# Expert results written home by scattered stores, stacked operands stored once per part, and stores issued by GpSimd in a four-layer transformer kernel

**Trace summary.** The page is one execution under the profiler, slowest core; times in us unless marked ns, Lnnn a source line. Parts: engine busy times, 40 slices in busy tenths (PEclk is TensorE's granted clock), DMA queues, the critical chain, the costliest instruction groups (busy, mean ns, idle before and its releaser), DMA issues. The chain is left out here.

```text
span 2099.9 us, 27763 instructions
## 1 busy us (share of the span) xinstructions
PE 1774.2 (84%) x9270; PEld 1159.2 (55%) x9270; DVE 1502.8 (72%) x2508; ACT 894.8 (43%) x1972; POOL 330.8 (16%) x580
## 2 busy tenths in 40 slices
PE   6999999959889899899933689986996878648998
PEld 5344444348768766566622434445784656537786
DVE  4899999776656546665635479996444999976676
ACT  2577877845424233233312266775334222113321
POOL 1100000040301342100055100004022000014001
PEclk9799999979989899999965799998997998866999
DMA  6121111010000371212121442111000011111000
GB/s 200 61 75 32 39 38 35 12 61 18 1 8 1 131 310 53 71 57 67 46 65 48 146 166 61 58 41 44 17 1 6 6 18 20 18 23 59 6 16 21
DMA packets 95758, 113.25 MB, mean 54 GB/s; under 512 B 43905, under 2 KB 65921, under 8 KB 93698
## 3 DMA queue, kind: packets, MB, share of 16 engines
q1 hardware_dynamic: 91234, 98.69, 14.8%
q0 software_dynamic: 4384, 12.78, 1.9%
HBM read 70.18 MB, written 41.25 MB: 53 GB/s over the span
## 5 line engine op out<-in xcount | busy, mean ns | idle before, releaser
L616 DVE TENSOR_REDUCE l_MX_s<-l0a_SM 128x2 f32<-128x1024 f32 x256 | 303.8, 1221 | 20.9 <-PE l0a_SM L605 20.4
L682 ACT ACTIVATE l0a_PT<-l0a_ST 128x512 f32<-128x512 f32 x512 | 271.5, 602 | 92.4 <-PE l0a_ST L674 92.2
L1772 PE MATMUL l3a_sc<-l3a_PRD_s,ident 128*128 128x256 f32 x512 | 138.7, 438 | 43.5 <-DVE l3a_PRD_s L1826 43.5
L616 DVE TENSOR_REDUCE l2x_MX_s<-l2a_SM 128x2 f32<-128x1024 f32 x128 | 150.7, 1221 | 32.9 <-PE l2a_SM L605 32.8
L682 ACT ACTIVATE l2a_PT<-l2a_ST 128x512 f32<-128x512 f32 x256 | 137.6, 599 | 66.6 <-PE l2a_ST L674 66.0
L1772 PEld LDWEIGHTS l3a_sc<-l3a_PRD_s,ident 128*128 128x128 f32 x512 | 113.1, 224 | 66.3 <-DVE l3a_PRD_s L1826 46.9
L674 PE MATMUL l0a_ST<-l_QA_s,l_KA_s 50*128 50x512 f32 x512 | 146.4, 435 | 0.7 <-ACT l0a_PT L682 0.7
L695 PE MATMUL l0a_PV<-l0a_PT,l_VA_s 128*32 128x512 f32 x1024 | 138.1, 611 | 3.0 <-ACT l0a_PT L682 0.4
L605 PE MATMUL l0a_SM<-l_KA_s,l_QA_s 48*128 48x512 f32 x512 | 135.7, 492 | 5.6 <-DVE l_MX_s L616 4.5
L1383 PE MATMUL l1e_UG<-l1e_wall_s,l1e_XTb_s 128*128 x312 | 140.3, 592 | 0.0
L1476 DVE TENSOR_TENSOR l1e_H_s<-l1e_SU_s,l1e_UG 128x512 f32<-128x512 f32 x55 | 37.8, 688 | 123.6 <-PE l1e_UG L1383 123.6
(11 more groups left out here) (482 smaller groups left out, 4335.9 us busy)
## 6 DMA issues: line engine op xcount, KB each, us to landing
l1e_wall_s<-l_w SPq DMA_DIRECT2D x8, 1536.0 KB, 19.9
l_QA_s<-l_Qs SPq DMA_DIRECT2D x64, 96.0 KB, 2.3
l_KA_s<-l_Ks SPq DMA_DIRECT2D x128, 48.0 KB
l2x_QA_s<-l_Qs SPq DMA_DIRECT2D x64, 96.0 KB, 2.5
l2x_KA_s<-l_Ks SPq DMA_DIRECT2D x64, 96.0 KB, 2.5
l_gathered<-l1e_zero_s SPq DMA_DIRECT2D x1, 4992.0 KB, 18.2
l1e_Xg_s<-l_gathered SPq DMA_DIRECT2D x39, 128.0 KB, 2.1
l_results<-l1e_Yb_s SPq DMA_DIRECT2D x39, 128.0 KB, 1.7
```

What stands on the lines that cost most here:

```text
L616: e.tensor_reduce(to, SM[:, number["max", u, i] % 2], AXX, ALU.max).then_inc(mx_done, 1)
L682: e.activation(PT[:, (u * NS + s) % 4, a, :], ST[:, n % 3, :], ACT.Exp).then_inc(exp_done, 1)
L1772: mm = e.matmul(sc_ps[:, t % 2, 0:H * H], core.ident[:], PRD[:, t % 2, d, :], start=(d == 0), stop=(d == HD - 1))
```

**Timings so far.**

| what | before |
|---|---|
| time, median of 3 runs | 2102.24 us (2101.28 to 2104.08) |
| the profiled execution's own time | 2101.11 us |
| its span in the trace | 2099.9 us |
| TensorE busy (matmul) | 1774.2 us, 84% |
| VectorE busy | 1502.8 us, 72% |
| ScalarE busy | 894.8 us, 43% |
| GpSimd busy | 330.8 us, 16% |
| DMA queue of the hardware | 91234 packets, 98.69 MB |
| DMA queue that GpSimd feeds | 4384 packets, 12.78 MB |

**Reference program.**

```python
x = _layernorm(x + _L0_attn_ref(x, ...))
x = _layernorm(x + _L0_ffn_ref(x, ...))
x = _layernorm(x + _L1_attn_ref(x, ...))
x = _layernorm(x + _L1_ffn_ref(x, ...))
x = _layernorm(x + _L2_attn_ref(x, ...))     # 16 heads of 16 channels
...
def _L1_ffn_ref(x, gate_w, base_gate_up, base_down, expert_gate_up, expert_down):
    H, I, E, K = (256, 512, 8, 2)
    base_y = _silu_mul(x @ base_gate_up) @ base_down
    xf = x.reshape(-1, h)
    probs = softmax(xf @ gate_w, axis=-1)
    w, idx = top_k(probs, K)
    w = w / w.sum(axis=-1, keepdims=True)
    comb = zeros((n, n_exp)).at[arange(n)[:, None], idx].add(w)
    for e in range(n_exp):
        y = _silu_mul(xf @ expert_gate_up[e]) @ expert_down[e]
        out = out + comb[:, e:e + 1] * y
    return out.reshape(b, s, h) + base_y
...
def _L2_attn_ref(query, key, value, Wqkv, Wproj, bproj):
    attn = softmax(einsum('gqd,gkd->gqk', q, k) * norm, axis=-1)
    ctx = einsum('gqk,gkd->gqd', attn, v)
    ...
```

**Patch.** Three things are done. Each block's results go to DRAM by an indirect store to the row of (choice, token) from which they came, so that the combine stage reads them with plain loads, two tiles at a time; the row numbers are written into an owner map of 4,992 words (GpSimd, 32 indirect stores), read back by SyncE in one transfer, and rows of padding go to rows behind the real ones. The loads and stores of the decoded weights move from GpSimd to SyncE, and the result buffer has four parts. In layer 2 (one head to a stack) queries and keys are stored once per part, and a unit loads the high part twice. The operand stores of batches 1 to 3 in both attentions are issued by GpSimd.

```diff
@@ -350,13 +350,13 @@
                     e.wait_ge(ahead.set, ahead.n_set)
                     for u in range(4):
                         ahead.load(e, u)
+            @block.gpsimd
+            def _(e):
+                if ahead is not None:
+                    ahead.prepare(e)
                     e.wait_ge(fm_lo, 2 * len(tiles))
                     ahead.store(e, 1)
-            @block.gpsimd
-            def _(e):
-                if ahead is not None:
-                    ahead.prepare(e)
             @block.scalar
             def _(e):
@@ -462,12 +462,12 @@
         self.made = big.sem("made")
         self.set = big.sem("set")
         self.n_set = 2 * self.hg + 2
-        self.q_count = 16 * 2
-        self.k_count = 16 * 2 * self.hg
+        self.q_count = 16 * 2 if self.hg == 2 else 16 * 6
+        self.k_count = 16 * 4
         self.MX = big.sb("MX", [P, 2, 4, P])
         self.VA = big.sb("VA", [P, 4, TPB, 32 if heads == 4 else 64])
-        self.stacked = [big.sem(f"stacked{b}") for b in range(B)]
-        self.n_stacked = 16 * 3 * (2 + (1 if self.hg == 2 else 2))
+        self.stacked = [big.sem("stacked0")] + [big.kept_sem(f"stacked{b}") for b in range(1, B)]
+        self.n_stacked = 16 * 3 * 3 if self.hg == 2 else 16 * 2 * 4
         self.zeroed = big.sem("zeroed")
     def prepare(self, e):
@@ -511,7 +511,11 @@
                     continue
                 rows, at = (64, b) if tiles is self.k and self.hg == 2 else (P, i)
                 heads = rows // self.hd
-                for n, part in enumerate((0, 0, 1) if tiles is self.q else (0, 1, 0)):
+                if self.hg == 1:
+                    parts = (0, 1)
+                else:
+                    parts = (0, 0, 1) if tiles is self.q else (0, 1, 0)
+                for n, part in enumerate(parts):
                     e.dma_start(to[heads * at:heads * at + heads, n],
                                 tiles[part][0:rows, at, :].bitcast(F32)).then_inc(self.stacked[b], 16)
@@ -521,11 +525,18 @@
         span = ROWS // self.hg
         for j in range(2):
             at, head = GROUP * j, self.hg * (2 * u + j)
+            if self.hg == 1:
+                q_to, k_to = self.QA[:, u % 4, :].bitcast(F32), self.KA[:, u % 4, 0, :].bitcast(F32)
+                for n, part in enumerate((0, 0, 1)):
+                    e.dma_start(q_to[at + 16 * n:at + 16 * n + 16], self.Qs[head, part]).then_inc(self.q_in[u % 4], 16)
+                e.dma_start(k_to[at:at + 32], self.Ks[head].rearrange("n x s -> (n x) s")).then_inc(self.k_in[u % 4], 16)
+                e.dma_start(k_to[at + 32:at + 48], self.Ks[head, 0]).then_inc(self.k_in[u % 4], 16)
+                continue
             e.dma_start(self.QA[at:at + ROWS, u % 4, :].bitcast(F32),
                         self.Qs[head:head + self.hg].rearrange("a n x s -> (a n x) s")).then_inc(self.q_in[u % 4], 16)
             for v in range(self.hg):
                 e.dma_start(self.KA[at + span * v:at + span * (v + 1), u % 4, v, :].bitcast(F32),
-                            self.Ks[u if self.hg == 2 else head].rearrange("n x s -> (n x) s")).then_inc(self.k_in[u % 4], 16)
+                            self.Ks[u].rearrange("n x s -> (n x) s")).then_inc(self.k_in[u % 4], 16)
 def attention_phase(core, tag, ops, V, O, heads, hd, o_at, residual_bias, next_raw):
@@ -707,14 +718,14 @@
                 for u in range(4, NU):
                     need(e, st_ready, (u - 3) * n_st)
                     ops.load(e, u)
-                    if u in (5, 8):
-                        ops.store(e, 2 if u == 5 else 3)
             @block.gpsimd
             def _(e):
                 for u in range(NU):
                     i, r = divmod(u, 4)
                     need(e, pv_step, (u - 3) * NS)
+                    if u in (5, 8):
+                        ops.store(e, 2 if u == 5 else 3)
                     if G == 4:
                         e.tensor_copy(VA[:, u % 4, :, 0:hd], V[:, i, :, r * hd:(r + 1) * hd]).then_inc(va_ready, 1)
                     else:
...
-        Yb = ph.sb("Yb", [P, 2, D])
+        Yb = ph.sb("Yb", [P, 4, D])
+        ids = ph.sb("ids", [P, 2 * NT], I32)
+        goes = ph.sb("goes", [P, N_BLK], I32)
...
@@ -1306,6 +1323,16 @@
                                 core.arrays[name][:, a - at_col:b - at_col]).then_inc(piece_in[n % 2], 16)
                 at_col += cols
+        def store_piece(e, n):
+            e.wait_ge(lk, LK_OPS * (n + 1))
+            e.dma_start(core.arrays[looked_up][:, n * LW:(n + 1) * LW], piece[n % 2]).then_inc(piece_out[n % 2], 16)
+        def reload_piece(e, n):
+            e.wait_ge(piece_out[n % 2], 16 * (n // 2))
+            load_piece(e, n)
         def loads_until(n):
             starts = [0]
@@ -1322,23 +1349,32 @@
                 e.dma_start(gathered.rearrange("(b p) c -> p b c", p=P),
                             zero[:].unsqueeze(1).broadcast_to([P, N_BLK, D])).then_inc(zeroed, 16)
                 e.dma_start(lut[:], core.arrays[table].partition_broadcast(P)).then_inc(lut_in, 16)
+                for n in range(2):
+                    load_piece(e, n)
+                e.dma_start(ids[:], core.arrays["l1_ids"]).then_inc(ids_in, 16)
+                e.dma_start(owner, core.arrays["l1_dump"]).then_inc(blank_in, 16)
                 for x in range(N_EXP):
                     e.dma_start(wall[:, x * E_COLS:(x + 1) * E_COLS], src_w[x]).then_inc(wall_in, 16)
+                store_piece(e, 0)
+                reload_piece(e, 2)
                 e.wait_ge(scattered, 16 * 2 * NT)
-                for b in range(N_BLK + 5):
-                    if b < N_BLK:
-                        need(e, tx_ready, b - 3)
-                        e.dma_start(Xg[:, b % 4, :], gathered[b * P:(b + 1) * P, :]).then_inc(xg_in[b % 4], 16)
-                    if b == 4:
+                stores = {8: 1, 14: 2, 20: 3, 26: 4, 31: 5, 37: 6}
+                for b in range(N_BLK):
+                    need(e, tx_ready, b - 3)
+                    e.dma_start(Xg[:, b % 4, :], gathered[b * P:(b + 1) * P, :]).then_inc(xg_in[b % 4], 16)
+                    if b == 6:
+                        e.wait_ge(marked, 16 * 2 * NT)
+                        e.dma_start(goes[:], owner.rearrange("(b p) o -> p (b o)", p=P), allow_slow_non_contiguous=True).then_inc(goes_in, 16)
                         e.wait_ge(y_ready, NT)
                         core.load_raw(e, next_raw)
                         core.load_bias(e, next_bias)
-                    if b >= 5:
-                        n = NT + b - 5
-                        e.wait_ge(y_done, n + 1)
-                        e.dma_start(results[(b - 5) * P:(b - 4) * P, :], Yb[:, n % 2, :]).then_inc(y_stored[n % 2], 16)
+                    if b in stores:
+                        store_piece(e, stores[b])
+                    if b - 1 in stores and stores[b - 1] + 2 < N_PIECE:
+                        reload_piece(e, stores[b - 1] + 2)
+                store_piece(e, N_PIECE - 1)
                 for i in range(2):
-                    e.wait_ge(y_stored[i], 16 * len(range(NT + (NT + i) % 2, N_ALL, 2)))
+                    e.wait_ge(piece_out[i], 16 * (N_PIECE // 2))
             @block.gpsimd
             def _(e):
@@ -1347,25 +1383,29 @@
                 e.wait_ge(tri_set, 1)
                 e.affine_select(out=upper[:], in_=ones[:], compare_op=ALU.is_gt, fill=0.0,
                                 base=0, pattern=[[1, P]], channel_multiplier=-1).then_inc(tri_set, 1)
-                for n in range(2):
-                    load_piece(e, n)
                 e.wait_ge(zeroed, 16)
                 e.wait_ge(slots_done, 2)
                 for t in range(NT):
                     for j in range(2):
                         e.indirect_dma_start(out=gathered, out_offset=bass.IndirectOffsetOnAxis(ap=slots[:, j, t:t + 1], axis=0),
                                              in_=core.X[:, t, :], in_offset=None).then_inc(scattered, 16)
+                e.wait_ge(ids_in, 16)
+                e.wait_ge(blank_in, 16)
+                for t in range(NT):
+                    for j in range(2):
+                        e.indirect_dma_start(out=owner, out_offset=bass.IndirectOffsetOnAxis(ap=slots[:, j, t:t + 1], axis=0),
+                                             in_=ids[:, j * NT + t:j * NT + t + 1], in_offset=None).then_inc(marked, 16)
                 e.wait_ge(scattered, 16 * 2 * NT)
                 e.wait_ge(y_done, NT)
                 e.tensor_tensor(core.X[:], core.X[:], own[:], ALU.add).then_inc(own_added, 1)
-                for n in range(N_PIECE):
-                    e.wait_ge(lk, LK_OPS * (n + 1))
-                    e.dma_start(core.arrays[looked_up][:, n * LW:(n + 1) * LW], piece[n % 2]).then_inc(piece_out[n % 2], 16)
-                    if n + 2 < N_PIECE:
-                        e.wait_ge(piece_out[n % 2], 16 * (n // 2 + 1))
-                        load_piece(e, n + 2)
-                for i in range(2):
```

(56 more changed lines are left out.)

**Estimate beforehand.** It took TensorE to pace the experts' stage and VectorE the new combine stage. Its terms, -21 (combine) + 4 + 1 (experts) - 2 (attention) = -18 us, gave 2084 us, between 2068 and 2097.

**Outcome.** Change in run time: -1.8%.

The changed kernel takes 2065.35 us (median of 4 runs, 2063.72 to 2068.01) where the kernel before took 2102.39 us (2101.28 to 2104.08): a ratio of 0.9824, with a 95% interval of 0.9807 to 0.9841, or 37.0 us less. The profiled execution took 2062.5 us in its span.

What follows compares the result with a forecast made beforehand.

Steps and rivals of the forecast that it cites:

- 21 us less in the combine stage: Combine stage: plain loads replace GpSimd's gathers, VectorE then sets the pace, about 42 us in place of about 63 us.
- 5 us more in the experts' stage: Experts' stage, paced by TensorE: 4 us of stall from the map's read, 1 us for a later last scatter.
- 2 us less in layer 2's attention: Layer 2's attention: ten loads a unit, 4.2 us, fit in about 7 us; stores on GpSimd free SyncE at the start.
- hold up the token tiles for 4 us: Experts' stage: the map's 4,992 words, about 17 us on the gathered tokens' queue, stall it 4 us.
- the last scatter land 1 us late: End of the experts' stage: the last scatter lands later than a plain store, costing 1 us.
- The way in which it could have ended slower: Experts' stage: 32 us of marks and 17 us of map both stall TensorE, about 2130 us; slower by over 0.2%: 0.07.

**Why the prediction was wrong, and where it was right.**

The prediction was a sum: 21 us less in the combine stage, 5 us more in the experts' stage, 2 us less in layer 2's attention, 18 us less in all, with a range from 2068 to 2097 us. Measured were 37.0 us less, 2065.35 us. The direction and the place of the largest term were right. Two terms were too small on the same side: the combine stage by 7.5 us and layer 2's attention by 7.8 us. Either miss alone would have left the kernel at about 2076 us, inside the range; together, with the experts' stage 2.2 us cheaper than forecast, they took it out. The step that failed in its mechanism is that of layer 2, where TensorE's waits for loads were put at nothing; in the combine stage the mechanism was right and the size was off. The three terms as measured make -35.5 us; the other 1.5 us lie outside the places that the prediction named and are not shown to come from the change.

**The main cause of the measured gain is that GpSimd no longer issues gathers in the combine stage.** A kernel with only the combine stage changed, which leaves out the gather by token and combines rows in block order, took 2068.72 us against 2102.21 us, and its trace was 28.6 us shorter from the end of layer 1's attention to layer 2's first projection matmul. The counter-test settles which property of the gathers cost: with two gathers a tile issued by GpSimd again into a buffer that nobody reads, while VectorE's rows still came by plain loads, the changed kernel went from 2065.35 back to 2092.79 us, VectorE idled 20.1 us for GpSimd's reciprocal root again (20.0 us before, 0.8 us after), and the stage took 56.7 us between its first and last transposes (56.9 us before, 31.1 us after). GpSimd's time to issue held up the small computations that VectorE waits for; the landing of the gathered rows did not set the pace: of the 15.4 us that VectorE idled ahead of its first sums before, 12.7 us were one wait ahead of the stage's first tile.

**The combine term was forecast as -21 us and came out as -28.5 us,** 25.8 us between the stage's first and last transposes and 2.7 us in the handover behind them. The prediction took VectorE's busy time from the trace before, 34.3 us for four kinds of instruction, and added the aggregation and some handovers, about 42 us. From VectorE's first sum to the end of its last norm it measured 61.5 us before and 34.4 us after, against about 63 and 42 us in the prediction. Two things were missed. First, the norm's own time was not a constant: its median was 820 ns before and 382 ns after. These lines of the combine stage before show why (start us, us, what):

```profile
1122.31 0.57 POOL L210 TENSOR_TENSOR l1c_rstd_s<-l1c_ve_s,l1c_half_s 128x1 f32<-128x1 f32 x1
1122.87 0.71 POOL L257 TENSOR_TENSOR XT_lo<-l1c_xf_s,XT_hi 128x256 fp32r<-128x256 f32 x1
1122.92 0.82 DVE L232 TENSOR_SCALAR X<-l1c_R_s,l1c_mv_s,l1c_rstd_s 128x256 f32<-128x256 f32 x1 [1.51 <-POOL l1c_rstd_s L210]
```

After, two tiles at the end of the stage:

```profile
1103.01 0.72 POOL L257 TENSOR_TENSOR XT_lo<-l1c_xf_s,XT_hi 128x256 fp32r<-128x256 f32 x1
...
1103.72 0.38 DVE L232 TENSOR_SCALAR X<-l1c_R_s,l1c_mv_s,l1c_rstd_s 128x256 f32<-128x256 f32 x1
...
1104.80 1.55 POOL L257 TENSOR_TENSOR XT_lo<-l1c_xf_s,XT_hi 128x256 fp32r<-128x256 f32 x2
1104.87 0.81 DVE L232 TENSOR_SCALAR X<-l1c_R_s,l1c_mv_s,l1c_rstd_s 128x256 f32<-128x256 f32 x1 [0.76 <-POOL l1c_rstd_s L210]
```

Before, the norm waited for the reciprocal root, and so it began just as GpSimd went on to its subtraction, and took 0.82 us beside it. After, the root is ready early and the norm begins when the subtraction is over: 0.38 us. Only the last tile still shows the old pairing, and there the norm takes 0.81 us again. Over the stage this is 11.9 - 6.5 = 5.4 us. The Trainium skill's page "SBUF — State Buffer", section "Who interferes with whom", states that VectorE in some modes and GpSimd share one pair of ports and that the second to start is blocked; the trace agrees in so far as the norm that starts 0.05 us behind the subtraction takes 0.44 us longer than one that starts clear of it. It does not show a block over the whole subtraction: the norm ended 0.16 us after it, and takes 0.38 us alone. In which mode the norm runs no trace here says. Second, the projection behind the stage began 5.4 us in place of 8.1 us after the last transposes; with the idle gathers back it was 8.1 us again. Besides, the handovers came out smaller than allowed for: the four kinds of instruction took 28.8 us after, and the whole 34.4 us.

**The experts' stage was forecast to pay 5 us, by a mechanism that didn't occur, and paid 2.8 us by another.** The prediction had the read of the owner map, 17 us of transfers by its estimate, hold up the token tiles for 4 us, and the last scatter land 1 us late. GpSimd had the map 5.7 us after it was issued, and TensorE waited for a token tile once, 1.1 us. What was lost instead lies at the stage's end, where GpSimd writes the last results with an indirect store: 12.1 us pass between the last result copy and GpSimd's next work, 2.5 us before; with plain stores in place of the scatter it was 3.4 us. Against it, the loop itself ran faster, as these waits of TensorE show (us in total, times, longest), before:

```profile
PE l1e_TH L1391 <- DVE l1e_H_s L1476: 6.6, 1, 6.6
```

and after:

```profile
PE l1e_TH L1431 <- DVE l1e_H_s L1516: 1.1, 1, 1.1
PE l1e_TX L1446 <- DMA l1e_Xg_s<-l_gathered: 1.1, 1, 1.1
```

Before, VectorE was held through GpSimd's addition of the base result and then had to wait for the next piece of indices, which GpSimd could reload only after that addition:

```profile
835.54 9.32 DVE L1587 TENSOR_TENSOR raw<-l1e_total_s,raw 128x536 f32<-128x536 f32 x1
849.87 0.44 DVE L1574 CAST l1e_idx_s<-raw 128x536 f32<-128x536 int32 x1 [5.00 <-DMA raw<-l_up]
850.22 0.68 DVE L1476 TENSOR_TENSOR l1e_H_s<-l1e_SU_s,l1e_UG 128x512 f32<-128x512 f32 x1
```

The first of these instructions takes 0.71 us elsewhere, and GpSimd's addition ran from 835.45 to 844.29 us; the wait of 5.00 us is for the reload. TensorE's twelve matmuls right behind that wait also took 4.5 us, where they take 2.5 us elsewhere. With the reloads on SyncE the first delay stays (9.63 us for one instruction), the second is gone, and the last result copy comes 339.6 us after the transposes of layer 1 in place of 345.8 us. No run moved the reloads alone; in the kernel with only the combine stage changed, where GpSimd still reloads, the wait of 6.6 us stayed.

**Layer 2's attention was forecast at -2 us and gave -9.8 us; this is the step that failed.** It said that ten loads of 418 ns make "4.2 us in a unit of about 7 us (225 us for 32), so it fits", and took 2 us off for the stage's start. It did not ask what the loads queue behind. Before, SyncE also issued 24 stores of later batches among the loads, at 0.6 to 1.9 us each, and TensorE's matmuls waited 6.4 us for loads, once behind each group of twelve. TensorE's waits for the queries (us in total, times, longest), before and after:

```profile
PE l2a_SM L605 <- DMA l2x_QA_s<-l_Qs: 6.4, 2, 3.5
...
PE l2a_SM L616 <- DMA l2x_QA_s<-l_Qs: 2.6, 2, 1.4
```

That is 3.8 us which the prediction had at nothing. The start, which it had at 2 us, moved by about 4 us: the attention began 50.6 us after the first projection matmul before and 46.5 us after. With nothing but the later batches' stores moved to GpSimd the kernel took 2091.48 us against 2100.53 us, 9.1 us less, and no wait for a load was left. With nothing but each part stored once and the high part loaded twice it took 2098.68 us, a ratio of 0.999 (0.998 to 1.0). On top of the moved stores this brought no gain that can be told from the spread: layer 2's projection and attention took 282.8 to 285.2 us in three traces with both and 285.7 us in the one with the moved stores alone.

**The way in which it could have ended slower** (the 32 indirect stores that write the owner map, the marks, and the map's read both holding up TensorE in full) didn't occur: the marks ran from 795.0 to 838.1 us, while TensorE shows no wait for them; behind the map's read it waited 1.1 us at most.

**What to carry to other kernels.**

In this kernel a gather kept GpSimd busy for 1.0 us, with 0.3 us to the next, and every small computation behind it in GpSimd's program waited too. Where such a computation feeds the critical engine, move the indirection to a stage in which that engine has time, and load plainly where it has not. When the stage's pace-setter is taken away, do not carry over the durations of the other engines' instructions, as some were long only because of the pairing that the old order forced. And before a queue is judged by whether its transfers fit into the period, look at what else stands between them in program order.

**What the runs showed of the hardware that was not expected.**

- VectorE's normalisation of 128x256 numbers took 382 ns and 820 ns with the same operands, depending on whether GpSimd's subtraction of 128x256 numbers runs beside it; a 128x536 addition took 9.32 us in place of 0.71 us beside GpSimd's 8.84 us addition.
- An experts' stage that ends on GpSimd's scatters left 12.1 us between its last result copy and the next stage, and 3.4 us with plain stores; the last scatter's issue ends 10.5 us before GpSimd's next work. Nothing in the trace names what fills it.
- With twelve stores of 256 KB from each of SyncE and GpSimd in layer 2's projection, GpSimd's took 9.1 to 12.7 us to land, and a load that depended on SyncE's own stores was held until 14.1 us after the last of them was issued, in place of 4.5 us.
